# Edge records: sorted by source first, and scattered beside two other stages instead of in one of their own

## What was changed

The sort by source is called first of all. It keeps `lo_e`, `oth_e` and `record`; the sort by destination writes `lo_d` and `oth_d` elsewhere. GpSimd blanks the records in the first sort, the rows in the second. The 52 groups of scatters are unrolled: 20 are issued by GpSimd in `place_edges`, 32 in the main loop of the pair experts, with a ring of four groups; in both stages the plain DMA queue loads the attributes, in the second one between weights and rows, and GpSimd copies the two node columns, which VectorE did before. The index is read from `record` in place. The stage of the scatters is gone.

```diff
--- before.py
+++ after.py
@@ -48,6 +48,8 @@
 QUADS = WT // Q
 BLANK = 64
 ROWS = 8192
+RING = 4
+EARLY = 20
 EPS = 1e-5
 BIG = 1e30
 assert NT % U == 0 and GROUPS % 2 == 0 and G % 2 == 0 and ET % SG == 0 and NP % (2 * CH) == 0
@@ -199,7 +201,7 @@
     m.tn2 = sb("tn2", [1, WP], I32)
     m.lo_e, m.oth_e = sb("lo_e", [P, ET]), sb("oth_e", [P, ET])
     edges = m.XN[:].rearrange("p t d -> p (t d)")
-    m.slot, m.type_e, m.col_e, m.row_e = (edges[:, k * ET:(k + 1) * ET] for k in range(4))
+    m.slot, m.type_e, m.col_e, m.row_e, m.lo_d, m.oth_d = (edges[:, k * ET:(k + 1) * ET] for k in range(6))
     m.record = sb("record", [P, ET], I32)
     m.forth, m.back = sb("forth", [P, 2, NT], I32), sb("back", [P, 2, NT], I32)
     m.expert = sb("expert", [1, 64], I32)
@@ -281,7 +283,8 @@
     incl = take(2 * ET, 2, ET)
     place = take(2 * ET, 2, ET)
     oh = view(m.AF, 0, NT * ET // 2).bitcast(BF16).rearrange("p (b t) -> p b t", t=ET)
-    slot, lo, oth = m.slot, m.lo_e, m.oth_e
+    slot = m.slot
+    lo, oth = (m.lo_e, m.oth_e) if by_source else (m.lo_d, m.oth_d)
     counts, tiles, first, start128 = take(NT), take(NT), take(NT), take(NT)
     tiles_i = take(NT).bitcast(I32)
     diagonal, start = take(NT), take(1)
@@ -290,8 +293,8 @@
     with Stage(nc) as st:
         loaded, dstep, binned, counted, totalled, based = (
             st.sem(s) for s in ("loaded", "dstep", "binned", "counted", "totalled", "based"))
-        compared, started_up, prefixed, read, initial = (
-            st.sem(s) for s in ("compared", "started_up", "prefixed", "read", "initial"))
+        compared, started_up, prefixed, read, initial, blanked, stored = (
+            st.sem(s) for s in ("compared", "started_up", "prefixed", "read", "initial", "blanked", "stored"))
         block = st.block()
 
         @block.sync
@@ -306,6 +309,11 @@
             nc.gpsimd.memset(ones, 1.0).then_inc(initial, 1)
             nc.gpsimd.iota(slot, [[0, ET]], base=WT * P, channel_multiplier=1,
                            allow_small_or_imprecise_dtypes=True).then_inc(initial, 1)
+            pool.wait_ge(initial, 2)
+            if by_source:
+                blank_records(nc, pool, m, m.WS, blanked, stored)
+            else:
+                blank_rows(nc, pool, m, m.WS, blanked, stored)
 
         @block.tensor
         def _(pe):
@@ -371,14 +379,16 @@
                 c.step(v.tensor_copy(m.record[:], m.row_e))
 
 
-def place_edges(nc, m):
+def place_edges(nc, m, attr):
 
     HALF = NP // 2
     R = SG
     with Stage(nc) as st:
         packed, hot, used, placed, dstep, dstep2 = (
             st.sem(s) for s in ("packed", "hot", "used", "placed", "dstep", "dstep2"))
-        blanked, stored, zeroed, cleared = (st.sem(s) for s in ("blanked", "stored", "zeroed", "cleared"))
+        filled = st.sem("filled")
+        arrived, sent = st.sems("arrived", RING), st.sems("sent", RING)
+        records = view(m.WS, 0, RING * SG, EA + 4)
         both = view(m.BB, 0, ET)
         near = view(m.BB, ET, ET)
         halves = m.BB[:, 2 * ET:2 * ET + R * 3 * P].bitcast(F16).rearrange("p (u c) -> p u c", u=R)
@@ -395,15 +405,23 @@
 
         @block.gpsimd
         def _(pool):
-            blank_records(nc, pool, m, m.WS[:, 0:BLANK * (EA + 4)], blanked, stored)
-            blank_rows(nc, pool, m, m.WS[:, BLANK * (EA + 4):], zeroed, cleared)
+            send_groups(nc, pool, m, records, range(EARLY), arrived, sent, filled)
+
+        @block.sync
+        def _(sp):
+            for g in range(EARLY):
+                if g >= RING:
+                    sp.wait_ge(sent[g % RING], g // RING * 16 * SG)
+                load_group(sp, attr, records, g, g % RING, arrived)
+            for u in range(RING):
+                sp.wait_ge(sent[u], len(range(u, EARLY, RING)) * 16 * SG)
 
         @block.vector
         def _(dve):
             v, c = nc.vector, Chain(dve, dstep)
-            c.step(v.tensor_scalar(both, m.lo_e[:], 8.0, 8.0, ALU.mult, ALU.add))
+            c.step(v.tensor_scalar(both, m.lo_d, 8.0, 8.0, ALU.mult, ALU.add))
             c.step(v.tensor_tensor(both, both, m.type_e, ALU.add))
-            c.step(v.tensor_scalar(near, m.oth_e[:], float(HALF), None, ALU.subtract))
+            c.step(v.tensor_scalar(near, m.oth_d, float(HALF), None, ALU.subtract))
             with dve.Fori(0, ET // R) as i:
                 for u in range(R):
                     t = i * R + u
@@ -448,56 +466,30 @@
             mm.then_inc(placed, 1)
 
 
-def scatter_records(nc, m, attr):
...
+def load_group(sp, attr, records, g, u, arrived):
+
+    sp.dma_start(records[:, u * SG:(u + 1) * SG, 0:EA], attr.rearrange("(t p) c -> p t c", p=P)[:, bass.ds(g * SG, SG), :]
+                 ).then_inc(arrived[u], 16)
+
+
+def send_groups(nc, pool, m, records, groups, arrived, sent, filled):
+
+    nc.gpsimd.memset(records[:, :, EA + 2:EA + 4], 0.0).then_inc(filled, 1)
+    pool.wait_ge(filled, 1)
+    for n, g in enumerate(groups):
+        u, r = n % RING, n // RING
+        mine, group = slice(u * SG, (u + 1) * SG), slice(g * SG, (g + 1) * SG)
+        if r:
+            pool.wait_ge(sent[u], r * 16 * SG)
+        nc.gpsimd.tensor_copy(records[:, mine, EA], m.oth_e[:, group]).then_inc(filled, 1)
+        pool.wait_ge(filled, 2 * n + 2)
+        nc.gpsimd.tensor_copy(records[:, mine, EA + 1], m.lo_e[:, group]).then_inc(filled, 1)
+        pool.wait_ge(filled, 2 * n + 3)
+        pool.wait_ge(arrived[u], r * 16 + 16)
+        for k in range(SG):
+            t = g * SG + k
+            nc.gpsimd.indirect_dma_start(m.rec2, bass.IndirectOffsetOnAxis(ap=m.record[:, t:t + 1], axis=0),
+                                         records[:, u * SG + k, :], None).then_inc(sent[u], 16)
 
 
 def blank_records(nc, pool, m, buf, blanked, stored):
@@ -1874,7 +1866,11 @@
     with Stage(nc) as st:
         names = ("turned", "shaped", "made", "active", "done", "ready", "smalls")
         turned, shaped, made, active, done, ready, smalls = (st.sem(s) for s in names)
-        R = 4
+        R = RING
+        filled = st.sem("filled")
+        arrived, sent = st.sems("arrived", RING), st.sems("sent", RING)
+        records = view(m.AF, 0, RING * SG, EA + 4)
+        assert EARLY + W == ET // SG
         camex, came1, came2, stored = (st.sems(s, R) for s in ("camex", "came1", "came2", "stored"))
         w1 = [view(m.BB, q * KD * HD, KD, HD) for q in range(2)]
         w2 = [view(m.BB, (2 + q) * KD * HD, KH, D) for q in range(2)]
@@ -1917,9 +1913,19 @@
                 sp.wait_ge(ready, d + 3)
                 sp.dma_start(rout[bass.ds(d, 1)].rearrange("o p s d -> (o p) s d"), ys[u % 2]).then_inc(stored[u], 16)
 
-            pipeline(sp, R, (4, load_rows), (3, load_w1), (2, load_w2), (0, store), total=W)
+            def load_records(d, u, r):
+                if not isinstance(d, int) or d >= RING:
+                    sp.wait_ge(sent[u], r * (16 * SG))
+                load_group(sp, a["edge_attr_64"], records, d + EARLY, u, arrived)
+
+            pipeline(sp, R, (4, load_rows), (3, load_w1), (2, load_w2), (0, store), (4, load_records), total=W)
             for u in range(R):
                 sp.wait_ge(stored[u], 16 * (W // R + (1 if u > 1 else 0)))
+                sp.wait_ge(sent[u], 16 * SG * (W // R))
+
+        @block.gpsimd
+        def _(pool):
+            send_groups(nc, pool, m, records, range(EARLY, ET // SG), arrived, sent, filled)
 
         @block.tensor
         def _(pe):
@@ -2847,14 +2853,13 @@
     with ExitStack() as ctx:
         m = setup_memory(nc, ctx)
         constants(nc, m, a["x"])
+        sort_slots(nc, m, a["src_cols"], a["dst_cols"], None, True)
         sort_slots(nc, m, a["dst_cols"], a["src_cols"], a["edge_type_8_cols"], False)
-        place_edges(nc, m)
+        place_edges(nc, m, a["edge_attr_64"])
         gin(nc, m, a)
         slice_attention(nc, m, a)
         graph_attention(nc, m, a)
         expert_pair(nc, m, a)
-        sort_slots(nc, m, a["src_cols"], a["dst_cols"], None, True)
-        scatter_records(nc, m, a["edge_attr_64"])
         edge_update(nc, m, a)
         one_expert(nc, m, a)
         relations(nc, m, a)
```

## What the kernel has to compute

```python
x = x + _L0_gnn_ref(_layernorm(x), edge_index, ...)
x = x + _L0_ffn_ref(_layernorm(x)[None], ...)[0]
x = x + _L1_gnn_ref(_layernorm(x), edge_index, ...)
x = x + _L1_ffn_ref(_layernorm(x)[None], ...)[0]
x = x + _L2_gnn_ref(_layernorm(x), edge_index, edge_attr_64, ...)
x = x + _L2_ffn_ref(_layernorm(x)[None], ...)[0]
x = x + _L3_gnn_ref(_layernorm(x), ..., src, dst, edge_type_8)
x = x + _L3_ffn_ref(_layernorm(x)[None], ...)[0]

def _L1_ffn_ref(x, Wr, br, ln_g, ln_b, W1, b1, W2, b2):
    ...
    top_p, top_idx = jax.lax.top_k(probs, TOP_K)         
    weights = top_p / top_p.sum(axis=-1, keepdims=True)
    ...
    h = jax.nn.gelu(jnp.einsum('end,edh->enh', xe, W1) + b1[:, None, :], approximate=False)
    y = jnp.einsum('enh,ehd->end', h, W2) + b2[:, None, :]
    ...
    out = (weights[:, :, None] * sel).sum(axis=1)

def _L2_gnn_ref(h, edge_indices, edge_attr, W1, b1, W2, b2, W_ih, b_ih, W_hh, b_hh):
    row, col = (edge_indices[0], edge_indices[1])
    edge_in = jnp.concatenate([h[row], h[col], edge_attr], axis=-1)
    msg = jax.nn.relu(edge_in @ W1.T + b1) @ W2.T + b2
    agg = jax.ops.segment_sum(msg, row, num_segments=h.shape[0])
    ...
```

## The kernel as it stood

| | us |
|---|---|
| median of 3 runs (lowest to highest) | 8116.16 (8109.06 to 8118.21) |
| profiled execution, its span | 8118.56, 8116.4 |
| PE, DVE, POOL busy over the span | 5962.4, 3623.2, 3219.4 |
| sort by destination: first and last instruction before placing | 13.75, about 104 |
| placing loop, VectorE's L416 | 110.3 to 398.5 |
| last product of the pair experts, first gather behind them | about 4304, 4308.92 |
| record scatters, L499 | 4471.3 to 4999.9 |

### One profiled run, no edit

The page is one execution under the profiler, slowest core; times in us unless marked ns, Lnnn a source line. Parts: engine busy times, 40 slices in busy tenths (PEclk is TensorE's granted clock), DMA queues, the critical chain, the costliest instruction groups (busy, mean ns, idle before and its releaser), DMA issues. The chain is left out here.

```text
span 8116.4 us, 97816 instructions
## 1 busy us (share of the span) xinstructions
PE 5962.4 (73%) x19831; PEld 3492.1 (43%) x19832; DVE 3623.2 (45%) x8772; ACT 1680.5 (21%) x4350; POOL 3219.4 (40%) x3264
## 2 busy tenths in 40 slices
PE   4768868876678877762993001899986997888599
PEld 0133333343433346652882001555554564333377
DVE  8954444444566666662115001555545002344333
ACT  0010020023267731111220001223232121000133
POOL 1047737740066657742002774455510000377200
PEclk9955566568789977775996555899997998765599
DMA  3023333330000023331551211333310002333200
GB/s 139 0 80 103 102 68 102 103 61 11 13 8 1 1 63 99 95 60 59 186 186 55 55 53 34 90 90 89 89 39 5 16 0 67 120 102 102 59 2 16
DMA packets 345813, 532.72 MB, mean 66 GB/s; under 512 B 125384, under 2 KB 252200, under 8 KB 344632
## 3 DMA queue, kind: packets, MB, share of 16 engines
q0 software_dynamic: 142592, 347.52, 16.1%
q1 hardware_dynamic: 203064, 183.67, 7.4%
HBM read 434.54 MB, written 96.41 MB: 65 GB/s over the span
## 5 line engine op out<-in xcount | busy, mean ns | idle before, releaser
L666 PE MATMUL ps<-work 128*128 128x256 f32 x2688 | 1478.9, 664 | 319.5 <-DMA work<-table,work 170.6
L650 POOL DMA_INDIRECT work<-table,work x896 | 871.4, 973 | 692.3 <-ACT work L641 421.5
L666 PEld LDWEIGHTS ps<-work 128*128 128x128 f32 x2688 | 641.4, 294 | 1156.5 <-DMA work<-table,work 411.8
L686 DVE TENSOR_TENSOR sums<-sums,ps 128x256 f32 x1344 | 565.1, 420 | 982.5 <-PE ps L666 587.0
L603 PE MATMUL ps<-ident,work 128*128 128x128 f32 x650 | 113.0, 337 | 814.0 <-ACT work L592 811.5
L2190 POOL DMA_INDIRECT work<-table,work x448 | 455.3, 1016 | 377.7 <-PE ps L2225 266.4
L650 POOL DMA_INDIRECT work<-table_rel,work x448 | 438.9, 980 | 355.6 <-ACT work L641 220.0
L1591 POOL DMA_INDIRECT wide<-table_gat,work x448 | 479.2, 1070 | 193.1 <-issue 131.8
L1478 POOL DMA_INDIRECT work<-table_max,work x448 | 443.1, 989 | 184.7 <-issue 111.1
L1495 PE MATMUL ps<-wide,work 128*128 128x512 f32 x896 | 490.1, 630 | 0.0
L499 POOL DMA_INDIRECT rec<-work,wide x416 | 403.0, 969 | 130.6 <-issue 126.5
(11 more groups left out here) (431 smaller groups left out, 9614.6 us busy)
## 6 DMA issues: line engine op xcount, KB each, us to landing
wide<-in_L_ffn_W SPq DMA_DIRECT2D x64, 1024.0 KB, 5.6
work<-table,work POOLq DMA_INDIRECT x1344, 2.8
table_rel<-wide SPq DMA_DIRECT2D x20, 1024.0 KB, 4.4
rec<-work POOLq DMA_DIRECT2D x7, 2176.0 KB, 7.0
work<-rec SPq DMA_DIRECT2D x112, 136.0 KB, 2.1
work<-in_edge_attr SPq DMA_DIRECT2D x52, 256.0 KB, 2.9
rows_in<-work POOLq DMA_DIRECT2D x11, 768.0 KB, 10.5
work<-rows_in SPq DMA_DIRECT2D x32, 256.0 KB, 5.6
```

Source lines behind the costliest of these rows:

```text
L650: nc.gpsimd.indirect_dma_start(rows[:, q, :], None, table, bass.IndirectOffsetOnAxis(ap=idx[:, q:q + 1], axis=0)).then_inc(gathered[q], 16)
L666: mm = nc.tensor.matmul(bank(u, s), S[:, q, :], rows[:, q, :], start=True, stop=True)
L686: v.tensor_tensor(at, at, bank(u, s), ALU.add).then_inc(added, 1)
```

## A guess before measuring

The prediction took GpSimd's issuing to pace the old scatter stage, VectorE to bound the placing loop and TensorE the main loop. From 8116 us it took 538 for the stage and added 30 for collisions: 7608 us, between 7560 and 7700.

## On the chip

Run time went down by 6.7%.

The changed kernel takes 7571.97 us (median of 4 runs, 7563.85 to 7577.44) beside 8116.57 us: a ratio of 0.933, 95% interval 0.9315 to 0.9345, 545 us less. The profiled execution has a span of 7575.7 us.

What follows compares the result with a forecast made beforehand.

Steps and rivals of the forecast that it cites:

- The size of the stage: Old scatter stage, from the end of the sort by source to about 5003 us: some 538 us would leave the path.
- GpSimd ends first in both hosts: Placing: scatters with copies and waits about 225 us beside 288; main loop: 326 us beside some 500; GpSimd finishes first.
- The DMA share: Main loop: the scatters' DMA, 101 us in all, brings 62 us to a loop at 54%, making it near 67%.
- The price of collisions: VectorE and GpSimd hinder each other: 20 us added on the placing, 10 us on the main loop for later weights.
- The strongest rival: GpSimd stalls beside VectorE's loop, expert transfers queue behind records: 204 and 326 us return, about 8110 us; within 0.2% given 0.02.

## Looking back

### Why the prediction was right, and where its sum was off

**The main cause.** The old scatter stage was time in which only GpSimd worked: 416 scatters, 1.27 us apart, with TensorE idle. With everything else of the change kept and the scatters put back, in their old form, into a stage of their own behind the experts, the stretch there grew by 540.5 us and the kernel took 8103.7 us instead of 7572.0. With all scatters left out, the kernel took 7565.9 us. So the scatters cost some 540 us in a stage of their own, and where they are now 6 us, which is not clear of the spread between runs.

**The size of the stage** was put at 538 us, from the end of the sort to the last scatter. It was 540.5. Right.

**GpSimd ends first in both hosts** held. In the placing it issued its last scatter at 435 us of a loop that ran to 486. That was 238 us after its first copy there, where the prediction had 225, chiefly because a scatter took longer there than alone (1.38 us from start to start, not 1.27). The main loop was put at some 500 us, which was the width of the window that was read; it is 458. At about 11 us a group, GpSimd should have been done in it after some 350 us; it took 429. The loads of attributes stand in the plain DMA queue in the turn of each tile, so a group can't go before its tile's turn:

```profile
POOL rec L491 <- DMA sums<-in_edge_attr: 96.5, 25, 8.4
```

This row of the changed kernel's waits (us in all, times, longest) says that GpSimd waited 96.5 us for them. Its last scatter still came 31 us before TensorE's last product, and the wait cost nothing.

**The DMA share** was put near 0.67 for the main loop, from 0.54 and the old stage's 19% of 533 us. It was 0.67 over a window of 506 us that opens 64 us ahead of the loop, like the one that was read, and 0.70 over the loop alone (0.55 before). A weight load of 1 MB landed in 5.8 us instead of 5.6, a load of rows in 6.6 instead of 5.6, and TensorE lost nothing by it: the main loop took 457.4 us, 458.1 before and 458.0 with no scatters.

**The price of collisions, 20 us in the placing and 10 in the main loop, is the step that failed.** Both loops were as long with their scatters as with all scatters left out, to within about 1 us (287.1 us both times; 457.4 and 458.0). The two prices make up most of the 36 us by which 7608 was too high; another 2.5 us is the stage's size. The 20 us came from a 3.9 us VectorE instruction that ran beside a GpSimd memset. What was wrong was to carry that from a memset to a scatter. The kernel before has both kinds of neighbour in its placing loop, in this view in order of time (start us, us):

```profile
161.72 0.30 DVE L412 TENSOR_SCALAR wide<-iotah,normed,wide 128x128 f16<-128x128 f16 x1
...
161.90 1.50 POOL L524 MEMSET work<- 128x1536 f32 x1 [1.29 <-DMA rec<-work]
161.95 1.50 DVE L414 TENSOR_SCALAR wide<-iotah,normed,wide 128x128 f16<-128x128 f16 x1
162.17 1.39 DVE L416 TENSOR_SCALAR wide<-iotah,normed 128x448 f16<-128x448 f16 x1
163.48 0.29 DVE L412 TENSOR_SCALAR wide<-iotah,normed,wide 128x128 f16<-128x128 f16 x1
...
163.69 2.75 POOL L528 DMA_DIRECT2D rows_in<-work  x4 [0.30 <-POOL work L524]
163.70 0.30 DVE L414 TENSOR_SCALAR wide<-iotah,normed,wide 128x128 f16<-128x128 f16 x1
```

VectorE stands still while GpSimd's 1.5 us memset runs, and runs at its usual 0.30 us beside GpSimd's DMA issues right behind it. The same view of the changed kernel, a scatter each 1.38 us:

```profile
250.25 0.30 DVE L432 TENSOR_SCALAR wide<-iotah,normed,wide 128x128 f16<-128x128 f16 x1
250.48 0.32 DVE L434 TENSOR_SCALAR wide<-iotah,normed 128x448 f16<-128x448 f16 x1
250.56 1.08 POOL L491 DMA_INDIRECT rec<-work,record  x1 [0.30 <-issue]
250.72 0.30 DVE L430 TENSOR_SCALAR wide<-iotah,normed,wide 128x128 f16<-128x128 f16 x1
...
251.94 1.08 POOL L491 DMA_INDIRECT rec<-work,record  x1 [0.30 <-issue]
...
253.32 1.08 POOL L491 DMA_INDIRECT rec<-work,record  x1 [0.30 <-issue]
```

The hindrance goes the other way: VectorE's instructions keep their 0.30 to 0.32 us (one of them took 0.47, and the next did not wait for it), and GpSimd's scatter takes 1.08 us instead of 0.97. The starts stand 1.38 us apart, as long as two rounds of VectorE's three instructions (0.69 us each). With all 416 scatters in the placing, the median fell from 1079 to 969 ns once VectorE's loop had ended, and beside a busy TensorE in the main loop it is 969 too, so it is VectorE's work that GpSimd waits for.

**The strongest rival** was that GpSimd would issue nothing beside a VectorE loop without gaps, and that the experts' transfers would queue behind the records, for about 8110 us and no gain. The same rows answer its first half: GpSimd is held up by 0.11 us a scatter. The main loop answers the second: it took 457.4 us with 256 scatters and 458.0 without. The Trainium skill, SBUF — State Buffer, "SBUF: two separate sides", says that VectorE in certain fast modes and GpSimd lock each other out of a pair of ports for the whole instruction, so that GpSimd can't write the descriptors of its DMAs. The trace agrees in direction (1079 against 969 ns), though no run shows whether VectorE was in such a mode. No DMA was starved here beyond that, and a likely reason, not tried, is that VectorE's instructions start 0.23 us apart, so that none could hold GpSimd up for long.

**What is left open.** The moves of the sort and of the blanking, with the scatters still in their own stage, made the kernel 9.5 us faster (ratio 0.9989, 0.9979 to 0.9998). Their two profiled executions lie 15.9 us apart, and some 4 us of that are the change's own. The stretch behind the experts is 92.1 us shorter (744.9 to 652.8), nearly all of it the sort. The placing loop starts 89.0 us later, and it takes 1.0 us less without the memset that stopped it. Most of the other 12 us lies between the placing loop and the main loop, which the change doesn't touch: that part took 3447.2 us before and 3439.9 with the scatters in their own stage. But it took 3452.1 us in the changed kernel, 3442.6 with no scatters and 3445.2 with only the main loop's scatters moved out. A single profile of each doesn't tell whether this is chance, or whether scatters in the placing cost the stages behind it a few us.

### What to carry to other kernels

A stage in which one engine only issues transfers can be hidden whole, if its input is ready earlier, under a stage that another engine bounds; check that each host is longer than its share at the issue pitch (here 160 scatters at 1.27 us, 204 us, under 288, and 256 of them, 326 us, under 458), because what doesn't fit comes back in full, as 306 us did when the placing had to take all 416. Price a neighbour by a row of the same kind of work: a GpSimd memset beside VectorE says nothing of a GpSimd DMA issue beside VectorE. Leaving the moved work out altogether measures what the host pays for it.

### What the hardware showed

VectorE's back-to-back fp16 instructions and GpSimd's instructions hinder each other unevenly: one GpSimd memset of 1.5 us stopped VectorE for over 1 us, while GpSimd's indirect DMA issue grew from 0.97 to 1.08 us and VectorE lost nothing over 160 of them. Of GpSimd's two small copies a group (128x8), which stand one behind the other, only the second is held up, as the rows of both lines show, each in the main loop and beside the placing loop:

```profile
L484 POOL COPY sums<-oth_e x32: 195/209/221, 3927.0 to 4351.7; 128x8 f32<-128x8 f32 x32
L484 POOL COPY work<-oth_e x20: 203/209/250, 197.2 to 424.6; 128x8 f32<-128x8 f32 x20
...
L486 POOL COPY sums<-lo_e x32: 196/198/200, 3927.2 to 4351.9; 128x8 f32<-128x8 f32 x32
L486 POOL COPY work<-lo_e x20: 323/326/568, 197.5 to 424.9; 128x8 f32<-128x8 f32 x20
```

For the second, 198 ns became 326; the first keeps 209. And a DMA share of 0.67, with 13 points of it above the share before, from scatters of 272-byte records and the loads of their attributes, didn't delay 1 MB weight loads enough to be seen on TensorE.
